# First layer: states and replicated delta*u kept in rows of 513 words, the buffers behind them moved by 20 words

### What does this kernel compute?

```python
def step(h, xs):                       # 256 channels x 16 states, over L positions
    d_t, B_t, C_t, u_t = xs
    dA = jnp.exp(d_t[..., None] * A)
    h = dA * h + (d_t * u_t)[..., None] * B_t[:, None, :]
    y = jnp.einsum('bdn,bn->bd', h, C_t)
    return (h, y)
_, ys = jax.lax.scan(step, h0, xs)
y = jnp.swapaxes(ys, 0, 1) + u * D
y = y * jax.nn.silu(z)
return y @ W_out.T
...
x = x + _L0_conv_ref(_gn(x), ...)      # layer 0, the scan
x = x + _L1_conv_ref(_gn(x), ...)      # layer 1, four 1x1 convolutions per depth
```

### What was edited?

The four rows of each state buffer `H` and the eight rows of `durep` get a stride of 513 words instead of 512, with the data behind the first word of each row. The buffers behind them, `dA`, `hc`, `dBu`, `crep`, `brep_odd`, `u`, `sz`, `delta`, `du`, `yo`, `ln` and `rows`, start 20 words (8 + 4 x 3) later than a multiple of 512; `dA` moves behind `H`. `drep` and all of the second layer's views stay where they were. No instruction, shape, wait or order is changed. The word in front of each row is neither written nor read.

```diff
--- before.py
+++ after.py
@@ -142,18 +142,28 @@
             return over(k, 4).rearrange("p (e l) -> p e l", e=4)
 
 
-        durep = over(0, 8).rearrange("p (e l) -> p e l", e=GROUPS)
-        dA = [fours(8 + 4 * i) for i in range(DR)]
-        H = [fours(16 + 4 * i) for i in range(HR)]
-        hc = [fours(28 + 4 * i) for i in range(CR)]
-        dBu = [fours(44 + 4 * i) for i in range(BR)]
-        crep = fours(52)
-        brep_odd = halves(56)
-        u = [halves(58 + 2 * i) for i in range(UR)]
-        sz = [halves(64 + 2 * i) for i in range(ZR)]
-        delta, du, yo = halves(70), halves(72), halves(74)
+        def spaced(k, n, past):
+
+            at = k * L + past
+            return arena[:, at:at + n * (L + 1)].rearrange("p (e l) -> p e l", e=n)[:, :, 1:]
+
+        def after(k, n, past):
+
+            return arena[:, k * L + past:(k + n) * L + past]
+
+        durep = spaced(0, 8, 0)
+        H = [spaced(8 + 4 * i, 4, 8 + 4 * i) for i in range(HR)]
+        past = 8 + 4 * HR
+        dA = [after(20 + 4 * i, 4, past).rearrange("p (e l) -> p e l", e=4) for i in range(DR)]
+        hc = [after(28 + 4 * i, 4, past).rearrange("p (e l) -> p e l", e=4) for i in range(CR)]
+        dBu = [after(44 + 4 * i, 4, past).rearrange("p (e l) -> p e l", e=4) for i in range(BR)]
+        crep = after(52, 4, past).rearrange("p (e l) -> p e l", e=4)
+        brep_odd = after(56, 2, past).rearrange("p (h l) -> p h l", h=2)
+        u = [after(58 + 2 * i, 2, past).rearrange("p (h l) -> p h l", h=2) for i in range(UR)]
+        sz = [after(64 + 2 * i, 2, past).rearrange("p (h l) -> p h l", h=2) for i in range(ZR)]
+        delta, du, yo = [after(70 + 2 * i, 2, past).rearrange("p (h l) -> p h l", h=2) for i in range(3)]
         soft = du
-        ln, rows = over(76, 1), [over(77 + i, 1) for i in range(2)]
+        ln, rows = after(76, 1, past), [after(77 + i, 1, past) for i in range(2)]
         drep = over(80, 8).rearrange("p (e l) -> p e l", e=GROUPS)
```

### What does the profiler show before the change?

How to read it: one execution, slowest core, us unless ns; L and a number is a source line. 1 busy time by engine, 2 the same in 40 slices (tenths; PEclk the granted TensorE clock), 3 DMA queues, 4 the chain that set the end, 5 groups by cost and what they waited for, 6 DMA issues and landing times. The chain is left out here.

```text
span 2410.1 us, 25383 instructions; the slowest of 8 cores (2400.7 to 2410.1 us)
## 1 busy us (share of the span) xinstructions
PE 1736.3 (72%) x8348; PEld 484.7 (20%) x8348; DVE 1955.9 (81%) x1650; ACT 1520.2 (63%) x2255; POOL 1819.1 (75%) x462
## 2 busy tenths in 40 slices
PE   1667767676676666667767666766665589999998
PEld 1212222122121111222212212211111122222221
DVE  4289898989898998989898898888999576666663
ACT  1456655666656656666565665566654278889997
POOL 2299999999999999999999999999999500000000
PEclk9878787778778877888787787787776699999999
DMA  6555555555566555556555555555554211000001
GB/s 186 133 119 127 138 140 130 131 123 123 137 135 140 131 133 140 123 135 139 135 130 126 123 129 137 141 135 125 144 124 108 88 36 28 13 11 10 10 10 14
DMA packets 146930, 261.70 MB, mean 109 GB/s; under 512 B 21648, under 2 KB 22496, under 8 KB 146800
## 3 DMA queue, kind: packets, MB, share of 16 engines
q1 hardware_dynamic: 142080, 253.84, 43.8%
q0 software_dynamic: 3280, 5.25, 1.5%
q10 hardware_dynamic: 1440, 0.99, 0.1%
HBM read 211.76 MB, written 48.23 MB: 108 GB/s over the span
## 5 line engine op out<-in xcount | busy, mean ns | idle before, releaser
L915 POOL TENSOR_TENSOR arena<-arena 128x2048 f32<-128x2048 f32 x255 | 1157.7, 4577 | 3.8 <-DVE arena L1072 3.8
L1072 DVE TENSOR_TENSOR_SCAN arena<-arena,carried,ps 128x512 f32<-128x512 f32 x512 | 612.5, 1258 | 1.3 <-ACT arena L780 1.3
L1081 DVE TENSOR_TENSOR_SCAN arena<-ps,carried,arena 128x512 f32<-128x512 f32 x512 | 612.5, 1258 | 0.7 <-POOL arena L927 0.7
L504 PE MATMUL ps<-arena,sel 128*32 128x512 f32 x2048 | 348.5, 760 | 356.3 <-POOL arena L915 344.1
L927 POOL TENSOR_TENSOR arena<-arena 128x2048 f32<-128x2048 f32 x128 | 586.4, 4581 | 19.5 <-DMA arena<-b_d 19.5
L789 ACT ACTIVATE ps<-arena,a_neg 128x512 f32<-128x512 f32 x512 | 348.8, 689 | 354.9 <-DVE arena L1072 353.1
L1169 DVE SCALAR_TENSOR_TENSOR arena<-arena,neg_p 128x2048 f32<-128x2048 f32 x128 | 299.4, 2351 | 123.3 <-PE ps L630 123.2
L950 POOL DMA_DIRECT2D out<-arena x16 | 13.9, 870 | 492.6 <-ACT arena L871 492.6
L1052 DVE TENSOR_TENSOR ps<-ps,arena 128x1024 f32<-128x1024 f32 x256 | 300.6, 1220 | 85.9 <-PE ps L488 85.9
L780 ACT ACTIVATE arena<-arena,a_neg 128x512 f32<-128x512 f32 x512 | 326.1, 708 | 1.3 <-DMA arena<-delta_d 1.0
L860 ACT ACTIVATE arena<-ps,b2t 128x1024 f32<-128x1024 f32 x256 | 272.9, 1126 | 49.3 <-PE ps L630 48.9
(11 more groups left out here) (137 smaller groups left out, 1554.1 us busy)
## 6 DMA issues: line engine op xcount, KB each, us to landing
arena<-du_d SPq DMA_DIRECT2D x256, 256.0 KB, 5.1
arena<-delta_d SPq DMA_DIRECT2D x256, 256.0 KB, 6.8
arena<-c_d SPq DMA_DIRECT2D x256, 128.0 KB, 4.0
delta_d<-arena SPq DMA_DIRECT2D x32, 512.0 KB, 4.3
du_d<-arena SPq DMA_DIRECT2D x32, 512.0 KB, 5.0
arena<-b_d SPq DMA_DIRECT2D x256, 64.0 KB, 3.9
arena<-in_x SPq DMA_DIRECT2D x16, 512.0 KB, 25.4
xr<-in_x SPq DMA_DIRECT2D x32, 256.0 KB, 2.7
```

What stands on the lines that cost most here:

```text
L504: a = mm(y_ps[32 * q:32 * q + 32, :], sel[:, :], hc[(UNITS * n + m) % CR][:, q, :], start=False, stop=g == 3)
L915: nc.gpsimd.tensor_tensor(hc[at % CR], H[at % HR], c, ALU.mult).then_inc(s_ch, 1)
L1072: V.tensor_tensor_scan(H[2 * at % HR][:, e, :], dA[at % DR][:, e, :], four[:, e, :], carried[:, m, e:e + 1], ALU.mult, ALU.add).then_inc(s ...
L1081: V.tensor_tensor_scan(H[(2 * at + 1) % HR][:, e, :], four[:, e, :], dBu[at % BR][:, e, :], carried[:, m, e:e + 1], ALU.mult, ALU.add).the ...
```

### How long did it take before?

| what | value |
|---|---|
| time, median of 3 runs | 2411.64 us |
| profiled execution, its own time | 2411.92 us |
| span of its slowest core | 2410.1 us |
| spans of the 8 cores | 2400.7 to 2410.1 us |
| busy: POOL (GpSimd) | 1819.1 us, 75% |
| busy: DVE (VectorE) | 1955.9 us, 81% |
| busy: PE (TensorE) | 1736.3 us, 72% |
| busy: ACT (ScalarE) | 1520.2 us, 63% |
| SyncE's DMA queue | 253.84 MB, 43.8% of 16 engines' span |

### What happened to the run time?

The edit saved 5.2% of the run time.

The kernel after the change takes 2286.42 us (its profiled execution; a second run took 2287.00), the kernel before 2411.64 (median of three). The ratio is 0.9481, 95% interval 0.9454 to 0.9509: 125 us, 5.2%, faster. Some executions of these kernels are lengthened by 50 us or more on part of the chip; the times, ratios and rows here are of cores and executions that are not.

The account below looks back on a forecast made before the run. The prediction took GpSimd's large products to bound the first layer, with the second layer untouched. It summed 2411.6 us before plus 0 to 4 us for the products, and predicted 2413 us, range 2390 to 2445.

Parts of the forecast that it names:

- GpSimd sets the pace of the first layer: First layer: GpSimd busy all 780 and 980 us of two windows, against VectorE's 701 and 884 us.
- 383 large products: GpSimd, first layer: 255 at 4577 ns and 128 at 4581 ns, 1744 us together; their duration was to decide.
- VectorE's scans: First layer: scans of 1258 ns might lose some, but VectorE stays below GpSimd with 10% to spare.
- the DMAs to the moved buffers: Writes to durep, crep and brep_odd: a few us per tile; even twice that stays behind GpSimd's queue.
- I expect 0 to 10 ns per product: GpSimd's large products in the first layer: the new layout adds 0 to 10 ns each, 4 us at most.
- no price for a break in the pattern: GpSimd's products: 2407 against 4577 ns gives 2170 ns for 1024 more columns, the same with or without a break.
- The prediction's tile of some 57 us: First layer, GpSimd's work per tile: 12 large products of 4.58 us plus one of 2.41 us.
- operands that hinder each other at whole-row distances: GpSimd's large products: the offset shortens them until VectorE binds, 2300 us; faster by over 2% had chance 0.12.
- The other rival: GpSimd reads odd-start rows slower: 5% on its products, 88 us, 2500 us; slower by over 2% had chance 0.17.

### Why was the prediction wrong?

**What was right.** GpSimd sets the pace of the first layer and its 383 large products decide the time: the gain is 12 products x 0.358 us = 4.30 us per tile of 56.10 us. Nothing else had to move: VectorE's scans stayed at 1256 ns, the DMAs to the moved buffers landed within 0.6 us of their old times, and no instruction was added.

**The step that failed.** "I expect 0 to 10 ns per product", at most 4 us in all, was wrong; 358 ns came off each of the 383, and the kernel took 2286 us, not 2413. The step was argued from the product of 1024 columns (2407 ns) against those of 2048 (4577 ns): 2170 ns for 1024 more columns, some 237 ns fixed, and so no price for a break in the pattern. Two products cannot show that, as a line goes through any two points. What it says of the break is true all the same: alone on a core, a product of 2048 columns takes 4492 ns whether its second input is one joined run or one row repeated four times, and with the old addresses and the first input's rows read in the order 0, 2, 1, 3 a tile still took 56.10 us. But in every product compared the two inputs stood a whole number of 512-word rows apart. The comparison held constant the very thing that the change altered, and could say nothing about it. (The prediction's tile of some 57 us, added up from recorded durations, was 56.10 us from start to start, as the records overlap; nothing hung on that.)

**The main cause.** GpSimd multiplies two inputs faster in rows where the first starts 2 or 3 words past the second, modulo 4 words (call this the distance). Alone on a core, a product of 4 x 512 columns takes 4492 ns with all rows at distance 0, 4148 ns with two rows of four at 2 or 3 (the layout of the change), 3813 ns with all four. Rows of 513 words walk the first input through all four distances against the repeated row of B or C, so two rows in four are cheap, 2 x 171 = 342 ns of the 358; the other 16 ns are not explained. In the whole kernel, the rows of 513 words alone brought it from about 2409 to about 2289 us, the 20 words alone left it unchanged (ratio 1.0009), because 20 is a multiple of 4, and rows of 528 words gained nothing (2414 us). Joined rows of 512 words in place of the padded ones, the first inputs moved by 2 words and the second by 4, gave 2265 us; with the first moved by 1 word, no change (ratio 0.998).

**The rival that came nearest.** The prediction named operands that hinder each other at whole-row distances and are freed by an offset, at 2300 us; any gain over 2% had a chance of 0.12. Its time was near the measured 2286 us and its kind was right. That its time came so near was partly luck: VectorE was to bind, but in the layout of the change GpSimd still does (busy 774 of 780 us), as only half of its rows are cheap, and not every offset frees them. The other rival, slower reads from an odd start, did not show: alone on a core, a joined first input took 4488 ns from word 1 against 4492 from word 0.

**Where the rest went.** 383 products x 0.358 us are 137 us, and the kernel gained 125. GpSimd's waits for VectorE's scans grew from 3.8 to 14.6 us, which is 11 of the missing 12.

**Why every product cost the same before.** All starts were multiples of 512 words, so every row stood at distance 0. The Trainium skill, GPSIMD Engine Reference, section "Instruction dispatch", explains the cost of a two-input operation by two read streams that share one SBUF read port and calls about 2.5 cycles an element its floor. In its section "Elementwise — side-by-side cycle accounting" the Trainium skill gives 4497 ns for the addition of 2048 fp32 columns and puts the cost per element down to this floor. The 4492 ns measured here for a multiplication agree with it, but 3812 ns for the same product with other addresses show that it is no floor; the measurement decides. Why the distance of the inputs matters no run here shows, and it stays open.

### What carries over to other kernels?

Where GpSimd multiplies two fp32 inputs in SBUF and sets the pace, look at the distance of their start addresses (first input minus second), row by row: 2 or 3 words modulo 4 cost 15% less per product (3813 against 4492 ns) than 0 or 1, and buffers that start at multiples of 4 words all sit at 0. It takes no instruction, only an offset of the buffer, and the padding of rows gives just half. An offset of 2 words is the safe choice, as it is 2 in either direction; 3 words was timed for the product alone and only with the first input ahead. Other data types and operations than the fp32 product were not tried. What a cheaper product is worth depends on the next engine: the second half of the gain brought some 22 us, as GpSimd then waited 121.9 us for VectorE's scans. When rows of a profile are compared to price a change, ask whether they differ in what the change alters: two rows with the same addresses modulo 4 cannot price an address.

### What did the runs show of the hardware that was not expected?

- The effect has two classes by distance modulo 4 words, {0, 1} and {2, 3}, with sharp levels: 4492, 4148 and 3813 ns for none, two and four cheap rows. At an unchanged class of distance, an odd start, a broken run and the output's address cost or gain less than 10 ns.
- The recorded duration of a product says less than the step to the next. In the kernel with rows of 528 words the slowest core recorded 4920 ns per product while one of its tiles took 56.29 us, against 56.10 us before the change; in the kernel before, core 2 recorded 4513 ns and core 5 4629 ns, and their spans were 2400.7 and 2401.0 us.
- DMAs that write rows of 2048 bytes to starts 1 to 8 words past a multiple of 512 words (delta*u, replicated) landed in 5.0 us, against 5.1 us at whole-row addresses.
